# A two-layer graph network: the first two query tiles of layer 0 gathered together, both adjacency tiles transposed ahead

## The chip, the core and the metric

The kernel runs on one core of a Trainium2 chip. The metric is the device time of one execution in microseconds. The core has five engines with a queue each: TensorE (PE), VectorE (DVE), ScalarE (ACT), GpSimd (POOL) and SyncE (SP), which issues all DMAs here. Semaphores order them.

## What is computed

Two layers over 4096 nodes with 512 features, 8 heads of 64. Layer 0 is an additive graph attention; the origin's term is the same for a whole row of the softmax and cancels, so each node j has one weight per head, exp(t_j), and the layer is a masked weighted sum over the adjacency:

```
h = max(layernorm(x), 0)
mx = einsum('nf,hfd->hnd', h, W);  t = einsum('hnd,hd->hn', mx, a_dst)
attn = softmax(where(adj > 0, s_i + t_j, -inf))
x = x + concat_heads(einsum('hij,hjd->hid', attn, mx))
h = max(layernorm(x), 0)                    # layer 1: dot-product attention
atts = softmax(q k^T / 8 - 1e16 * (1 - max(adj, I)))
x = x + einsum('hqm,hmk,hko->qo', atts, v, Wo)
```

## The kernel before

The nodes lie in 32 tiles of 128 rows, in 8 blocks of 4 tiles. The part that matters here is the passage between two stages of layer 0.

**Nodes.** `block_a(g, ...)` exists on PE, DVE and ACT and works on one block: PE transposes the normalised rows and multiplies by W (four fp32 matmuls per node tile), ACT copies the product into `nodes` (semaphore `a_mx`), DVE copies the transposed rows for PE (`copy_ha`) and reduces the logits `tall` (`logits_a`).

**The weights.** After the last block DVE takes the extremes of the logits, POOL spreads them over the partitions, ACT makes `expt = exp(tall)`, and DVE weighs the nodes block by block: `weigh(g)` multiplies by the weight in place, ACT copies the result to fp16 (`emx_pair`, semaphore `b_hi`), and `rest(g)` writes the remainder as a second fp16 part (semaphore `b_low`). A flag in `wide_range`, read into a register of each engine, chooses between this form (two parts, the one that runs here) and one with three bf16 parts; PE's code of both forms is written out one behind the other.

**The gathering.** For each of 32 query tiles the adjacency rows (fp32) are loaded by SP in four chunks (`load_adj`), cast to bf16 by DVE (`cast_tile`, semaphore `c_cast`), transposed by PE (`transpose_adj`, eight 128x128 transposes per quarter, semaphore `c_tr`) and copied by ACT as fp8 into one of two buffers `adjt[:, u, :]` (`adjt_piece`, semaphore `c_adjt`). Then PE gathers, in 32 steps of two matmuls of 512 columns and one of 24: sums of the weighted nodes in `bank[u]`, denominators in `bank[2 + u]`. `attend(t, u, ...)` does one tile and transposes tile t + 1 quarter by quarter between its own quarters. `finish_tile(t, ...)` on DVE takes the diagonal out of `adjt` (`diag_made`), forms denominators, divides (`c_acc` frees the bank), adds x and stores statistics.

**What sets the order.** Every engine runs the order written in its own program; nothing is scheduled. PE: all blocks, the transposing of tile 0, a wait for `e_low`, then the tiles; only tile 0 waits for `b_low` group by group. DVE: `cast_tile(0)` ahead of block 6 (`NB - 2`), the last two blocks, the extremes, `cast_tile(1)`, the weighing, and then for each tile t `cast_tile(t + 2)` and `finish_tile(t)`. ACT: the blocks, `adjt_tile(0)`, `exp`, the fp16 copies, then `adjt_tile` of the others. SP, in a loop over pairs of tiles: `load_x(t + 1)`, `load_adj(t + 2)`, `store_adjt(t + 1)`, `store_diag(t)`, `store_x1(t)`; so the load of tile 3 is queued behind the stores of tile 0.

In the rows `score` and `bank` are PSUM banks, `wide` and `work` are two SBUF regions that hold different tiles in turn (`emx_pair`, `hta` in `wide`; `adjf`, `adjb`, `adjt`, `expt` in `work`).

Of the kernel before, what the change touches and what calls it, by code (L numbers as in the profile page):

```python
# [35 lines left out]
P = 128  # L36
N = 4096
D = 512
H = 8
HD = D // H  # L40
NT = N // P
# [3 lines left out]
NB = N // BLK  # L45
TB = BLK // P
CH = 4
# [24 lines left out]
def graph_layers(nc, x, adj, w0, a_dst, wk, wq, wv, wo, out):  # L72
    ctx = ExitStack()
    with ctx:
# [40 lines left out]
        adjt = part(work, 24 * KB, 8 * KB, FP8).rearrange("p (b n) -> p b n", b=2)  # L115
# [392 lines left out]
        def _(act):  # L508
# [17 lines left out]
            def block_a(g, more_stats, more, weights=()):  # L526
                if more_stats:
                    std_a(g + AHEAD)
                for j in range(TB):
                    t = g * TB + j  # L530
                    if more:
                        norm_a(g + 1, j)
                    if weights:

                        m = weights[j // 2]
                        if j % 2 == 0:
                            act.wait_ge(w_scale, 1)
                            nc.scalar.activation(wf[:, m, :], wf[:, m, :], ACT.Copy, scale=wscale[:, m:m + 1]).then_inc(w_scaled, 1)
                        else:
                            act.wait_ge(w_scaled, m + 1)  # L540
                            nc.scalar.copy(wsplit[:, m, 0, :], wf[:, m, :]).then_inc(w_hi, 1)
                    act.wait_ge(a_mm, 2 + t + 1)
                    settled(act)
                    nc.scalar.copy(nodes[:, bass.ds(t, 1), :].rearrange("p o d -> p (o d)"), bank[2 + j % 2]).then_inc(a_mx, 1)
# [8 lines left out]
            block_a(AHEAD + 2, True, True, (0, 1))  # L553
            block_a(AHEAD + 3, True, True, (2, 3))
            block_a(NB - 2, False, True)
            block_a(NB - 1, False, False)


            act.sem_inc(c_adjt, CH)

# [6 lines left out]
            def adjt_tile(n, u, i):  # L567
                act.wait_ge(c_mm, n + 1)
                act.wait_ge(diag_made, n + 1)
                act.wait_ge(adjt_out[u], 16 * (i + 1))  # L570
                for c in range(CH):
                    adjt_piece(n, u, c)

            adjt_tile(0, 0, 0)


            act.wait_ge(tsub_done, 1)
# [22 lines left out]
                    nc.scalar.copy(emx_pair[:, g * TB:(g + 1) * TB, 0, :], nodes[:, g * TB:(g + 1) * TB, :]).then_inc(b_hi, 1)  # L600


            with act.Fori(0, NT // 2 - 1) as i:
                adjt_tile(2 * i + 1, 1, i)
                adjt_tile(2 * i + 2, 0, i + 1)
            adjt_tile(NT - 1, 1, NT // 2 - 1)


            act.wait_ge(c_mv, NT)
# [81 lines left out]
        def _(dve):  # L691
# [49 lines left out]
            def block_a(g, more_stats, more, weights=()):  # L741
                if more_stats:
                    stats_a(g + AHEAD)
                for j in range(TB):
                    t = g * TB + j
                    if more or j < 2:
                        copy_ha(t + 2, j)
                    if j >= 2 and weights:
                        m = weights[j - 2]
                        nc.vector.tensor_reduce(wmax[:, m:m + 1], wf[:, m, :], AX.X, ALU.max,  # L750
                                                apply_absolute_value=True).then_inc(w_abs, 1)
                    logits_a(t, j)
                    if j == 0 and more_stats:
                        factors_a(g + AHEAD)

            def cast_tile(n):
                for c in range(CH):
                    dve.wait_ge(adj_in[c], 16 * (n + 1))
                    dve.wait_ge(c_tr, CH * n + c + 1)
                    nc.vector.tensor_scalar(adjb[:, c, :], adjf[:, c, :], 0.0, EDGE, ALU.is_gt, ALU.mult).then_inc(c_cast, 1)  # L760
# [26 lines left out]
                block_a(g, True, True)  # L787
            cast_tile(0)
            block_a(NB - 2, False, True)
            block_a(NB - 1, False, False)  # L790

            def norm_factors(n):
# [26 lines left out]
            nc.vector.reciprocal(mx_scale, mx_over).then_inc(b_seq, 1)  # L819
            dve.wait_ge(b_seq, 5)  # L820
            nc.vector.tensor_scalar(mx_over, mx_over, E_TOP, None, ALU.mult).then_inc(b_seq, 1)
            cast_tile(1)
            dve.wait_ge(exp_done, 1)

            def weigh(g):
# [241 lines left out]
        def _(pe):  # L1067
# [19 lines left out]
            def block_a(g, more):  # L1087

                for j in range(TB):
                    t = g * TB + j  # L1090
                    if more or j < 2:
                        transpose_a(t + 2, j + 2)
                    pe.wait_ge(a_ht, 2 + t + 1)
                    pe.wait_ge(a_mx, t + 1)
                    for c in range(FC):
                        last = nc.tensor.matmul(bank[2 + j % 2], hta[:, j % 2, c, :], w0_sb[:, c, :], start=c == 0, stop=c == FC - 1)  # L1096
                    last.then_inc(a_mm, 1)
# [3 lines left out]
            pe.wait_ge(w0_in, 16 * FC)  # L1101
            with pe.Fori(0, NB - 1) as g:
                block_a(g, True)
            block_a(NB - 1, False)


            def transpose_adj(n, c):
                pe.wait_ge(c_cast, CH + CH * n + c + 1)
                pe.wait_ge(c_adjt, CH * n + c + 1)
                for k in range(KC):  # L1110
                    last = nc.tensor.transpose(bank[4 + c].bitcast(BF16)[:, k * P:(k + 1) * P], adjb[:, c, k * P:(k + 1) * P], identb[:, :])  # L1111
                last.then_inc(c_tr, 1)

            for c in range(CH):
                transpose_adj(0, c)
            pe.wait_ge(e_low, 1)
            pe.wait_ge(e_zero, 1)

            def attend(t, u, first_tile, last_tile, emx_parts, e_parts, parts):
                pe.wait_ge(c_acc, t + 1)  # L1120
                for c in range(CH):
                    pe.wait_ge(c_adjt, CH + CH * t + c + 1)
                    settled(pe)
                    for k in range(c * KC, (c + 1) * KC):
                        first, last_k = k == 0, k == NT - 1
                        if first_tile and k % TB == 0:
                            pe.wait_ge(b_low, k // TB + 1)
                        w = adjt[:, u, k * P:(k + 1) * P]
                        for s in range(parts):
                            nc.tensor.matmul(bank[u], w, emx_parts[:, k, s, :], start=first and s == 0, stop=last_k and s == parts - 1)  # L1130
                        last = nc.tensor.matmul(bank[2 + u][:, 0:3 * H], w, e_parts[:, k, :, :].rearrange("p s h -> p (s h)"),  # L1131
                                                start=first, stop=last_k)
                    if c == CH - 1:
                        last.then_inc(c_mm, 1)
                    if not last_tile:
                        transpose_adj(t + 1, c)

            def attend_all(*how):
                for u in range(2):
                    attend(u, u, u == 0, False, *how)  # L1140
                with pe.Fori(1, NT // 2 - 1) as i:
                    for u in range(2):
                        attend(2 * i + u, u, False, False, *how)
                attend(NT - 2, 0, False, False, *how)
                attend(NT - 1, 1, False, True, *how)

            pe.wait_ge(b_flag, 1)
            is_wide = pe.value_load(wide_range[0:1, 0:1], min_val=0, max_val=1)
# [194 lines left out]
```

## Time and profile before

| | |
|---|---|
| three runs, median (lowest to highest) | 3018.15 us (3018.14 to 3018.78) |
| profiled execution | 3017.46 us |
| its span, first to last instruction | 3015.7 us |
| mean granted TensorE clock | 0.984 |
| busy: PE, DVE, ACT, POOL | 2873.2, 1967.7, 1826.2, 1745.4 us |

Times in the rows are us from the start of the span. The nodes of layer 0 end at about 163, the weighing runs to 205, the gathering to 715, and the rest is layer 1. A row of the timeline gives start, duration, engine, line and operation, output and inputs, the count of instructions merged into it, and in brackets the idle time ahead with what ended it.

### The profile page before, as it was taken

The page shows a single profiled execution, that of the slowest core. Times are in us where ns is not written, and L with a number is a line of the kernel's source. Part 1 is how long each engine was busy: PE and PEld are TensorE (multiplying, and loading weights), DVE is VectorE, ACT ScalarE, POOL GpSimd, SP SyncE. Part 2 cuts the span into 40 slices and gives each one's busy share as a digit, 9 for nine tenths or more (in the row PEclk, how much of TensorE's full clock was granted, in tenths as well). Part 3 has the DMA queues.
Part 4 walks back from the last instruction along what each step waited for, and adds up shares of the span by engine and source line. Part 5 has one row for each costly group of instructions (what it writes and reads, how often), then busy time and mean ns, then how long its engine had stood idle before and what let it go on. Part 6 is the DMA issues. An engine that isn't in the chain of part 4 may idle for free.

```text
span 3015.7 us, 51891 instructions
## 1 busy us (share of the span) xinstructions
PE 2873.2 (95%) x17712; PEld 1092.1 (36%) x17728; DVE 1967.7 (65%) x2226; ACT 1826.2 (61%) x1728; POOL 1745.4 (58%) x796
## 2 busy tenths in 40 slices
PE   7869999998999899999999999999999999999998
PEld 3435555554444323333323323323323332332332
DVE  7873333333444477777777777787776877787676
ACT  2442222222222378768868877886876886887785
POOL 0200000000222389879968978887987997898786
PEclk9989999999999899999999999999999999999999
DMA  7225555552000100100010010010010001001000
GB/s 212 87 82 199 187 202 185 193 200 95 29 31 36 60 4 8 39 25 5 29 40 5 18 40 11 8 40 25 5 44 25 5 26 37 11 12 37 26 1 22
DMA packets 95144, 176.63 MB, mean 59 GB/s; under 512 B 27728, under 2 KB 44112, under 8 KB 93904
## 3 DMA queue, kind: packets, MB, share of 16 engines
q1 hardware_dynamic: 94928, 173.83, 16.9%
q8 instruction: 126, 2.06, 0.3%
q14 instruction: 90, 0.74, 0.1%
HBM read 127.14 MB, written 46.66 MB: 58 GB/s over the span
## 4 chain that ended last, share of the span: by engine, by line
PE 83%; DVE 6%; issue 5%; POOL 2%; ACT 2%; DMA 1%; SPq 0%; DVEq 0%; ACTq 0%; POOLq 0%
PE bank L1259 26%; PE score L1223 20%; PE score L1130 15%; PE score L1187 6%; PE score L1237 5%; PE score L1175 3%; PE score L1243 3%; DVE work L1040 2%; POOL work L504 2%; ACT score L673 1%; PE score L1096 1%; PE bank L1111 1%; PE bank L1268 1%; PE score L1111 1%; DVE wide L980 1%
## 5 line engine op out<-in xcount | busy, mean ns | idle before, releaser
L504 POOL TENSOR_TENSOR work<-work 128x1024 f32<-128x1024 f32 x672 | 1583.5, 2356 | 192.7 <-DVE work L1040 146.0
L673 ACT ACTIVATE score<-score,small 128x1024 f32<-128x1024 f32 x1024 | 1185.5, 1174 | 322.7 <-PE score L1223 302.8
L1040 DVE TENSOR_TENSOR work<-score,wide 128x1024 f32<-128x1024 f32 x736 | 883.7, 1220 | 157.8 <-ACT score L673 128.5
L1223 PE MATMUL score<-wide 64*128 64x512 f16 x6144 | 760.5, 378 | 52.2 <-DVE work L1040 45.2
L1259 PE MATMUL bank<-work,nodes 128*64 128x512 f32 x2944 | 736.5, 604 | 11.1 <-DVE work L1040 11.0
L486 POOL TENSOR_TENSOR wide<-wide 128x512 bf16 (+1 forms) x64 | 66.4, 1039 | 782.2 <-issue 588.8
L1223 PEld LDWEIGHTS score<-wide 64*128 64x128 f16 x6144 | 254.5, 94 | 719.0 <-issue 233.7
L1130 PE MATMUL score<-wide,work 128*128 128x512 f16 x2048 | 490.6, 380 | 22.8 <-issue 15.1
L990 DVE SCALAR_TENSOR_TENSOR work<-score,work 128x1024 f32<-128x1024 f32 x256 | 313.2, 1223 | 218.8 <-ACT score L673 218.7
L672 ACT ACTIVATE wide<-score,small 128x1024 f32<-128x1024 f32 x288 | 346.7, 1204 | 103.4 <-PE score L1237 82.3
L1259 PE MATMUL bank<-wide,nodes 128*64 128x512 f32 x1152 | 297.0, 594 | 0.0
L1259 PEld LDWEIGHTS bank<-work,nodes 128*64 128x64 f32 x2944 | 187.9, 137 | 294.9 <-issue 206.3
L760 DVE TENSOR_SCALAR work<-work 128x1024 bf16<-128x1024 f32 x128 | 88.1, 694 | 283.6 <-DMA work<-in_adj_dram 194.2
L1187 PE MATMUL score<-wide,work 128*128 128x512 f16 x768 | 175.9, 383 | 5.2 <-POOL wide L486 4.4
L1237 PE MATMUL score<-wide,work 128*64 128x512 fp8e4 x1152 | 179.7, 392 | 0.0
L564 ACT ACTIVATE work<-bank 128x1024 fp8e4<-128x1024 bf16 x64 | 65.4, 1024 | 188.2 <-PE bank L1111 188.2
L1131 PE MATMUL score<-work 128*128 128x24 f16 x1024 | 179.1, 175 | 0.0
L1130 PEld LDWEIGHTS score<-wide,work 128*128 128x128 fp8e4 x2048 | 129.3, 96 | 133.3 <-issue 18.6
L564 ACT ACTIVATE work<-score 128x1024 fp8e4<-128x1024 bf16 x64 | 65.2, 1023 | 185.0 <-PE score L1111 185.0
L1131 PEld LDWEIGHTS score<-work 128*128 128x128 fp8e4 x1024 | 98.4, 96 | 124.5 <-issue 3.3
L500 POOL TENSOR_TENSOR work<-work 128x1024 f32<-128x1024 f32 x32 | 75.6, 2364 | 116.9 <-DVE work L997 103.5
L1259 PEld LDWEIGHTS bank<-wide,nodes 128*64 128x64 f32 x1152 | 81.6, 137 | 164.6 <-issue 164.6
(114 smaller groups left out, 1785.9 us busy)
## 6 DMA issues: line engine op xcount, KB each, us to landing
work<-in_adj_dram SPq DMA_DIRECT2D x128, 512.0 KB, 6.0
adjt_dram<-work SPq DMA_DIRECT2D x32, 512.0 KB, 2.7
wide<-adjt_dram SPq DMA_DIRECT2D x32, 512.0 KB, 3.4
nodes<-in_x_dram SPq DMA_DIRECT2D x8, 1024.0 KB, 13.4
work<-in_x_dram SPq DMA_DIRECT2D x32, 256.0 KB, 2.7
x_dram<-nodes SPq DMA_DIRECT2D x32, 256.0 KB, 2.0
q_dram<-wide SPq DMA_DIRECT2D x32, 256.0 KB, 2.0
wide<-q_dram SPq DMA_DIRECT2D x32, 256.0 KB, 2.8
```

The lines of the kernel that those rows point to most:

```text
L504: nc.gpsimd.tensor_tensor(pool_sum, pool_sum, prob[:, shared_place(k) % PB, :, :], ALU.add).then_inc(pool_added, 1)
L564: nc.scalar.activation(adjt[:, u, c * CW:(c + 1) * CW], bank[4 + c].bitcast(BF16), ACT.Copy, saturate=False).then_inc(c_adjt, 1)
L672: nc.scalar.activation(own_prob[place % OB], sc, ACT.Exp, bias=neg_shift, scale=alpha).then_inc(own_exp, 1)
L673: nc.scalar.activation(sc, sc, ACT.Exp, bias=neg_shift, scale=alpha).then_inc(s_exp, 1)
L990: nc.vector.scalar_tensor_tensor(out=own_sum, in0=sc, scalar=float(EDGE_BYTE), in1=own_sum, op0=ALU.mult, op1=ALU.add).then_inc(p_masked, 1)
L1040: nc.vector.tensor_tensor(prob[:, place % PB, :, :].rearrange("p h (t n) -> p h t n", t=TB), score[at % SB][:, :, :].rearrange("p h (t n) ...
L1130: nc.tensor.matmul(bank[u], w, emx_parts[:, k, s, :], start=first and s == 0, stop=last_k and s == parts - 1)
L1131: last = nc.tensor.matmul(bank[2 + u][:, 0:3 * H], w, e_parts[:, k, :, :].rearrange("p s h -> p (s h)"), start=first, stop=last_k)
L1187: last = nc.tensor.matmul(bank[4 + idx % 2], w[:, ws, c, pair * P:(pair + 1) * P], htd[:, u, hs, c, :], start=n == 0, stop=n == len(PRODUC ...
L1223: last = nc.tensor.matmul(score[buf][:, e, :], keys[rows, ks, r, kt * P:(kt + 1) * P], qs[r][rows, s, :], start=n == 0, stop=n == 2 and kt ...
L1237: last = nc.tensor.matmul(score[buf][cols, e, :], blocker[:, cols], mask_float[:, :, kt, :], start=False, stop=True)
L1259: last = nc.tensor.matmul(bank[6][e * HD:(e + 1) * HD, :], nodes[:, kt, (2 * r + e) * HD:(2 * r + e + 1) * HD], p[:, e, :], start=kt == 0, ...
```

## The change

On PE, DVE and ACT alike the transposing of both first tiles comes ahead of the weighing: tile 0 between the last two node blocks, tile 1 behind the last one. `attend_two` then gathers tiles 0 and 1 in turn within each group of four node tiles, waiting once per group for `b_low`; between the two tiles of the last group it transposes tile 2. `attend` keeps the other tiles; its steps are now in `gather`. On DVE `cast_tile(1)` moves from ahead of the weighing to ahead of the last block. On ACT the loop over tiles starts at tile 2, and tile 1's copies stand ahead of `exp`. SP is as it was.

```diff
@@ ACT
             block_a(NB - 2, False, True)
-            block_a(NB - 1, False, False)
...
             adjt_tile(0, 0, 0)
+            block_a(NB - 1, False, False)
+            adjt_tile(1, 1, 0)
...
-            with act.Fori(0, NT // 2 - 1) as i:
-                adjt_tile(2 * i + 1, 1, i)
-                adjt_tile(2 * i + 2, 0, i + 1)
-            adjt_tile(NT - 1, 1, NT // 2 - 1)
+            with act.Fori(1, NT // 2) as i:
+                for u in range(2):
+                    adjt_tile(2 * i + u, u, i)
@@ DVE
             block_a(NB - 2, False, True)
+            cast_tile(1)
             block_a(NB - 1, False, False)
...
-            cast_tile(1)
             dve.wait_ge(exp_done, 1)
@@ PE
             with pe.Fori(0, NB - 1) as g:
                 block_a(g, True)
-            block_a(NB - 1, False)
...
             for c in range(CH):
                 transpose_adj(0, c)
+            block_a(NB - 1, False)
+            for c in range(CH):
+                transpose_adj(1, c)
             pe.wait_ge(e_low, 1)
...
-            def attend(t, u, first_tile, last_tile, emx_parts, e_parts, parts):
+            def gather(u, k, emx_parts, e_parts, parts):
+                first, last_k = k == 0, k == NT - 1
+                w = adjt[:, u, k * P:(k + 1) * P]
+                for s in range(parts):
+                    nc.tensor.matmul(bank[u], w, emx_parts[:, k, s, :], start=first and s == 0, stop=last_k and s == parts - 1)
+                return nc.tensor.matmul(bank[2 + u][:, 0:3 * H], w, e_parts[:, k, :, :].rearrange("p s h -> p (s h)"),
+                                        start=first, stop=last_k)
+
+            def attend_two(*how):
+
+                pe.wait_ge(c_acc, 2)
+                pe.wait_ge(c_adjt, CH + CH * 2)
+                for g in range(NB):
+                    pe.wait_ge(b_low, g + 1)
+                    for u in range(2):
+                        for k in range(g * TB, (g + 1) * TB):
+                            last = gather(u, k, *how)
+                        if g == NB - 1:
+                            last.then_inc(c_mm, 1)
+                            if u == 0:
+                                for c in range(CH):
+                                    transpose_adj(2, c)
+
+            def attend(t, u, last_tile, *how):
                 pe.wait_ge(c_acc, t + 1)
...
             def attend_all(*how):
-                for u in range(2):
-                    attend(u, u, u == 0, False, *how)
+                attend_two(*how)
```

PE's program around the last node block, before. L1084 are transposes of node rows, L1096 the product with W, L1111 the transposing of an adjacency tile (16 instructions are two quarters), L1148 the read of the flag:

```order
L1102 COMPARE_AND_BRANCH
L1084 MATMUL score<-identf,wide 128x128 x4
L1096 MATMUL score<-wide 128x512 x4
L1084 MATMUL score<-identf,wide 128x128 x4
L1096 MATMUL score<-wide 128x512 x12
L1111 MATMUL score<-identb,work 128x128 x16
L1111 MATMUL bank<-identb,work 128x128 x16
L1148 TENSOR_LOAD wide_range
```

The same place now (the lines are 1083, 1095, 1109 and 1164):

```order
L1101 COMPARE_AND_BRANCH
L1109 MATMUL score<-identb,work 128x128 x16
L1109 MATMUL bank<-identb,work 128x128 x16
L1083 MATMUL score<-identf,wide 128x128 x4
L1095 MATMUL score<-wide 128x512 x4
L1083 MATMUL score<-identf,wide 128x128 x4
L1095 MATMUL score<-wide 128x512 x12
L1109 MATMUL score<-identb,work 128x128 x16
L1109 MATMUL bank<-identb,work 128x128 x16
L1164 TENSOR_LOAD wide_range
```

Tile 0's 32 transposes have moved ahead of the last block's four products, and tile 1's stand where tile 0's were.

DVE's program between the extremes and the first `weigh`, before. L815 writes the flag, L821 ends the scales, L760 is `cast_tile(1)`, L839 the read of the flag:

```order
L812 TENSOR_REDUCE small<-small 128x1
L814 TENSOR_SCALAR small<-small 128x1
L815 TENSOR_SCALAR wide_range<-small 128x1
L817 TENSOR_SCALAR small<-ext_all 128x1
L819 RECIPROCAL small<-small 128x1
L821 TENSOR_SCALAR small<-small 128x1
L760 TENSOR_SCALAR work<-work 128x1024 x4
L839 TENSOR_LOAD wide_range
```

The same place now:

```order
L812 TENSOR_REDUCE small<-small 128x1
L814 TENSOR_SCALAR small<-small 128x1
L815 TENSOR_SCALAR wide_range<-small 128x1
L817 TENSOR_SCALAR small<-ext_all 128x1
L819 RECIPROCAL small<-small 128x1
L821 TENSOR_SCALAR small<-small 128x1
L838 TENSOR_LOAD wide_range
```

The cast is gone from here; it now stands directly ahead of the copy `copy_ha` for node tile 30.

## Rows read from the trace of the kernel before

**Rows 1.** The page's part 4: the chain that ended last, shares by engine

```profile
PE 83%; DVE 6%; issue 5%; POOL 2%; ACT 2%; DMA 1%; SPq 0%; DVEq 0%; ACTq 0%; POOLq 0%
```

**Rows 2.** Stretches: length, busy us (instructions) per engine, PEclk, DMA share, GB/s

```profile
130.00:160.80 30.80, 29.91 (x85) 13.74 (x84) 23.82 (x35) 7.41 (x13) 3.10 (x1) 1.00 0.40 145
...
177.90:182.30 4.40, 4.38 (x15) 1.63 (x16) 4.40 (x3) 1.90 (x1) 0.00 (x0) 0.50 0.02 4
...
189.90:193.10 3.20, 3.20 (x19) 1.62 (x15) 3.20 (x2) 1.53 (x1) 0.00 (x0) 0.51 0.00 0
...
208.50:224.90 16.40, 16.40 (x132) 8.74 (x130) 5.93 (x13) 4.09 (x4) 0.00 (x0) 1.00 0.55 194
224.90:715.20 490.30, 490.30 (x3811) 260.24 (x3808) 173.67 (x384) 120.97 (x118) 0.00 (x0) 1.00 0.52 185
```

**Rows 3.** Timeline of PE, from the last node products to tile 2

```profile
150.07 10.46 PE L1096 MATMUL score<-wide 128*128 128x512 f32 x24
160.83 1.05 PE L1111 MATMUL score<-identb,work 128*128 128x128 bf16 x16 [0.29 <-ACTq L559]
161.72 1.06 PE L1111 MATMUL bank<-identb,work 128*128 128x128 bf16 x16
177.92 1.01 PE L1130 MATMUL score<-wide,work 128*128 128x512 f16 x2 [15.14 <-issue]
...
179.68 1.01 PE L1130 MATMUL score<-wide,work 128*128 128x512 f16 x2
...
189.33 0.60 PE L1130 MATMUL score<-wide,work 128*128 128x512 f16 x2 [2.48 <-DVE wide L833]
...
224.88 0.59 PE L1130 MATMUL score<-wide,work 128*128 128x512 f16 x2
```

**Rows 4.** Timeline of DVE: reductions, casts, weighing, tiles 0 and 1

```profile
147.87 0.68 DVE L738 TENSOR_REDUCE work<-wide 128x8 f32<-128x512 f32 x1
...
166.32 2.50 DVE L760 TENSOR_SCALAR work<-work 128x1024 bf16<-128x1024 f32 x4
168.74 2.35 DVE L829 SCALAR_TENSOR_TENSOR nodes<-nodes,small,work 128x2048 f32<-128x2048 f32 x1
...
173.59 2.29 DVE L833 TENSOR_TENSOR wide<-nodes,wide 128x2048 f16<-128x2048 f32 x1
...
200.38 4.50 DVE L833 TENSOR_TENSOR wide<-nodes,wide 128x2048 f16<-128x2048 f32 x2
...
205.47 1.90 DVE L760 TENSOR_SCALAR work<-work 128x1024 bf16<-128x1024 f32 x3 [0.36 <-DVE loops L871]
...
209.29 0.28 DVE L878 TENSOR_TENSOR diag<-work,loops 128x128 uint8<-128x128 uint8 x1
209.49 0.18 DVE L880 TENSOR_REDUCE small<-score 128x8 f32<-128x24 f32 x1
...
217.47 0.69 DVE L760 TENSOR_SCALAR work<-work 128x1024 bf16<-128x1024 f32 x1 [4.27 <-DMA work<-in_adj_dram]
220.35 0.69 DVE L760 TENSOR_SCALAR work<-work 128x1024 bf16<-128x1024 f32 x1 [2.19 <-DMA work<-in_adj_dram]
221.64 0.69 DVE L760 TENSOR_SCALAR work<-work 128x1024 bf16<-128x1024 f32 x1 [0.60 <-DMA work<-in_adj_dram]
...
225.69 0.28 DVE L878 TENSOR_TENSOR diag<-work,loops 128x128 uint8<-128x128 uint8 x1
...
235.37 0.69 DVE L760 TENSOR_SCALAR work<-work 128x1024 bf16<-128x1024 f32 x1 [5.41 <-DMA work<-in_adj_dram]
```

**Rows 5.** Timeline of ACT: the weights' exponential

```profile
166.75 0.51 ACT L578 ACTIVATE work<-work,small 128x256 f32<-128x256 f32 x1
```

**Rows 6.** Timeline of SP: issuing the adjacency loads of tiles 1 and 3

```profile
135.53 2.13 SPq L297 DMA_DIRECT2D work<-in_adj_dram  x4
...
213.32 2.34 SPq L297 DMA_DIRECT2D work<-in_adj_dram  x4
```

**Rows 7.** Landing of 20 adjacency loads (line 297), issued 135.5 to 248.1

```profile
DMA to landing us min/median/max: 3.9/5.8/7.4
```

More of the change, by code:

```diff
@@ L1124, in attend @@
                     for k in range(c * KC, (c + 1) * KC):
[L1125 to L1132, printed above, removed]
+                        last = gather(u, k, *how)
                     if c == CH - 1:
@@ L1138, in attend_all @@
             def attend_all(*how):
-                for u in range(2):
-                    attend(u, u, u == 0, False, *how)
+                attend_two(*how)
                 with pe.Fori(1, NT // 2 - 1) as i:
                     for u in range(2):
-                        attend(2 * i + u, u, False, False, *how)
-                attend(NT - 2, 0, False, False, *how)
-                attend(NT - 1, 1, False, True, *how)
+                        attend(2 * i + u, u, False, *how)
+                attend(NT - 2, 0, False, *how)
+                attend(NT - 1, 1, True, *how)
             pe.wait_ge(b_flag, 1)
```

## The prediction

> **What bounds the kernel now.** I began with the chain of waits [rows 1]: TensorE (PE) carries 83% of it, so only what moves PE's own stream moves the end. The table by stage [rows 2] then shows where PE isn't full. From 224.90 to 715.20 us, the gathering of tiles 2 to 31, PE is busy without a break at full clock; the tile just before, 208.50 to 224.90, likewise, 16.40 us. A tile is 32 steps (three matmuls on one block of 128 nodes) and four pieces of transposing; 16 transposes follow one another in 0.89 us (160.83 to 161.72) [rows 3], so a piece of 8 takes 0.45 and a step (16.40 - 4 x 0.45) / 32 = 0.456 us. Anything that makes tile 2 start earlier than its 224.88 [rows 3] therefore reaches the end one for one, as long as the stream behind it stays full.
>
> Ahead of that PE is not full. It ends the nodes at 160.53 (150.07 + 10.46), transposes tile 0 in 160.83 to 162.78, and then waits 15.14 us for the first gathering matmul at 177.92. VectorE (DVE) explains the rest [rows 4]: it weighs group by group, each `weigh` and `rest` together 4.47 us ((200.38 - 173.59) / 6), until 204.88. PE needs 4 x 0.456 = 1.8 us of that for one tile, so it waits at every group, as at 189.33 for 2.48 us; in two of those stretches the granted clock is the low level, 1.2 GHz (0.50 and 0.51) [rows 2], and a step takes 0.88 us (two steps from 177.92 to 179.68) [rows 3]. Tile 0 is held to that pace, and all of tile 1 comes after it. ScalarE (ACT) matters at one place: its `exp` ends at 167.26 [rows 5], and the weighing starts 1.48 us later.
>
> **The change, part by part.**
>
> *Both tiles in each group.* PE now does 8 steps, 3.65 us, per group of 4.47 us. Tile 1 moves into waits that are there anyway; that is the gain, and it is bounded by DVE's last `rest`.
>
> *Two transposings ahead.* Tile 0 is transposed before the last node block, tile 1 after it. The 32 transposes ahead of the block cost PE 1.95 us (160.83 to 162.78). PE's node stream has almost no waits there (29.91 of 30.80 us busy) [rows 2], so nothing hides them: the nodes end about 1.95 us later. Behind them tile 1 takes exactly the place that tile 0 had, on PE and on ACT (four copies, then `exp`), so `exp` ends at about 169.2. ACT's four copies of tile 0 fall where ACT waits for PE's 3.6 us matmuls, and cost nothing.
>
> *`cast_tile(1)` moved.* It stood between the scales and the weighing, 166.32 to 168.82. Its removal looks like 2.5 us, but the weighing needs `exp`, and behind that DVE's load of the flag and the branch; it began 1.48 us after `exp`, where the cast also ended. I count 0.1 us at most. At the new place the cast begins behind the last reduction of block 6, 147.87 + 0.68 = 148.55, takes 2.5 us, and delays the copy for node tile 30, which PE wants at about 155.4 (the transposes and node tiles 28 and 29 stand before). Covered by over 3 us. It also needs tile 1's load: issued 135.53 to 137.66 [rows 6], at worst 7.4 us to land [rows 7], so by 145.1; covered by 3.4 us.
>
> *DVE's end.* The weighing runs 1.95 us later: the last `rest` but one ended at 200.38 + 2.29 = 202.67 and now at 204.6, the last at 206.85.
>
> *PE's catching up.* If PE starts at 177.92 + 1.95 = 179.9 and the clock stays low for the 4.4 us that it did [rows 2], five steps go at 0.88 and three at 0.456: group 0 ends at 185.7, and with 3.65 us each group 5 at 204.0. So PE is waiting again when group 6 is ready at 204.6. Were the whole of group 0 at the low clock, it would be 0.6 us late. Then: group 6 to 208.25; four steps of tile 0 to 210.1; four pieces of tile 2's transposing, 1.8 us, to 211.9 (`cast_tile(2)` starts at 205.47 + 1.95 = 207.4 and is through at 209.9); four steps of tile 1 to 213.75. **Tile 2 starts at 213.75 instead of 224.88: 11.1 us.** Its other needs hang on tile 0's end at 210.1 and are short: one copy of ACT for its first quarter, and on DVE a reduction, a reciprocal and two products that free tile 0's bank (`c_acc`), the head of the chain costed next.
>
> *What is late next.* Tile 2's first quarter is followed by the transposing of tile 3, which wants its adjacency cast. That chain starts with tile 0's end and does not shrink: from the denominators of tile 0 (209.49) through x1, SP's stores and the load issued at 213.32 [rows 6] to the first cast of tile 3 it takes 217.47 - 209.49 = 7.98 us [rows 4]. Before there were 11 us to spare, as tile 1 lay between. Now: 210.2 + 7.98 = 218.2, cast ended 218.9, while PE wants it at 213.75 + 3.65 = 217.4. **A new wait of 1.5 us.** Nearest rows for its bounds: at the odd tile the way from the diagonal to the first cast was 9.68 us (225.69 to 235.37) against 8.18 (209.29 to 217.47), 1.5 us more; and the store of tile 2's transposed adjacency now meets these loads, since its data are ready by 214.6. Half a megabyte at the stage's 194 GB/s [rows 2] is 2.7 us. From below: if DVE or PE reach tile 0's end 1 us sooner, the wait is about 0. So 0 to 5.7 us, and I take 1.5, since the row of the same place in the loop gives it. What speaks for the low end: SP issues that store behind the four loads. The Trainium skill, "DMA: Bandwidth & Descriptors", section "Queues, rings and completion order", says that on each DMA engine descriptors are consumed in ring order; by it the store takes nothing from the loads and the 2.7 us fall away, and the wait would be 1.5 to 3.0; no row of this trace has a store right behind such loads, so the range doesn't use it.
>
> *Tile 4.* The chunks of tile 3 come 2.9, 1.3 and about 1.3 us apart [rows 4], the last cast ends at 224.3, tile 1's diagonal follows, and 9.68 us later tile 4's first cast, ended at 234.7. PE wants it at 218.9 + 0.45 + 3 x 4.10 + 3.65 = 235.3. A margin of 0.6 us only, no wait by these rows. From tile 5 on the chain's round of about 14.5 us falls behind PE's 16.4 and the margin grows.
>
> **Sum.** 11.1 - 1.5 = 9.6 us earlier. The profiled execution took 3017.46 us (span 3015.7, 1.8 around it); 9.6 less is 3007.9. It lies 0.7 under the median of the three runs, 3018.15, so the forecast is **3008.6 us**. What 0.2% means here: 6 us, about what a measurement of this kernel can tell from no change.
>
> **Rivals.**
>
> *A, no new wait* (loads of tile 3 in time): the whole 11.1 us, 3007.0. Speaks for it: only 1.5 us are missing. Against: the chain from 209.49 to 217.47 has no slack in it that the change touches. 0.12.
>
> *B, the adjacency loads become the bound for a while*: the wait at tile 3 is 4 to 5.7 us and the 0.6 us at tile 4 are gone: a gain of 5 to 7, 3011 to 3013.2. For: the odd row's 1.5 us, the store among the loads. Against: the store is issued last. 0.15, half of it on either side of 0.2%.
>
> *C, slower: PE keeps the low clock for the pair.* All 64 steps at 0.88 us and the pieces at 0.89 from 179.9: 179.9 + 56.3 + 3.6 = 239.8, tile 2 15 us later than before, 3033. It decides from 11.1 / 0.42 = 26 steps beyond the first five on. For: the stretch fell to 1.2 GHz again and again. Against: the falls came after waits of 2.5 us, and the waits will be 4.47 - 3.65 = 0.8 at most; the nodes' stream, with waits of about that length, held 1.00 [rows 2]. 0.05 for slower, 0.02 more for just eating the gain.
>
> *D, the pair does not start with the weighing*: tile 1's transposing, or the cast ahead of it, comes late (covers 3 and 3.4 us above), everything behind shifts by it, and of the gain less than 6 us are left: 3012 to 3018. 0.06.
>
> **Chances.** Forecast (3006.5 to 3011) 0.60, A 0.12, B 0.15, C 0.07, D 0.06. Faster by over 0.2%: 0.60 + 0.12 + 0.08 + some of D's edge = 0.81; within 0.2%: 0.07 + 0.02 + 0.05 = 0.14; slower 0.05. The range goes from rival A less 2 us (the low clock falls elsewhere behind a shifted start; 4.4 us at 1.2 GHz are worth 2.2) to rival B's end plus 1: 3005.0 to 3014.0, leaving out C and part of D.
>
> **What would show it.** DVE's first `weigh` at about 170.7 and last `rest` ending at about 206.9; PE's waits inside the pair only from group 6 on and at full clock after the first 5 us; tile 0's end near 210 and tile 2's first step near 213.8; one wait of PE on DVE's cast (`c_cast`) of 1 to 2 us in front of tile 3's first transposes; the last gathering matmul at about 705.6 instead of 715.2; after it the same as before. Wrong would be: waits on the cast at tile 4 and later, a granted clock of 0.5 beyond 186, a weighing later than 171, or a difference that arises behind 715.

## The result and the profile after

The changed kernel takes 3010.51 us (median of 14 runs, 3004.18 to 3013.73) against 3018.24 us (14 runs, 3016.44 to 3021.0) for the kernel before: a ratio of 0.997, 95% interval 0.9962 to 0.9978. By the medians it is 7.7 us less; by the interval 6.6 to 11.5 us less. The forecast was 3008.6, with a range from 3005.0 to 3014.0.

| | before | after |
|---|---|---|
| profiled execution, us | 3017.46 | 3012.99 |
| its span, us | 3015.7 | 3011.2 |
| mean granted TensorE clock | 0.984 | 0.986 |
| busy PE, DVE, us | 2873.2, 1967.7 | 2872.9, 1969.0 |

The profiled execution is only 4.5 us shorter, and 3.28 us that it lost are not the change's: ahead of the first changed instruction the nodes are already late. Node tile 27's products began at 142.33 in the kernel before and begin at 145.61 here. Three views of the kernel after show where such time goes (columns of a timeline: start, duration, engine, line and operation, output and inputs, count, idle time ahead).

PE, a node tile that took 5.37 us instead of the usual 3.60 (the granted clock was 0.67 there; the same tile took 3.67 us at 1.00 in the kernel before):

```profile
75.85 5.37 PE L1095 MATMUL score<-wide 128*128 128x512 f32 x8
```

DVE, three of the products behind the logits:

```profile
97.92 0.69 DVE L732 TENSOR_TENSOR wide<-nodes,wide 128x512 f32<-128x512 f32 x1 [2.91 <-ACT nodes L544]
100.90 4.10 DVE L732 TENSOR_TENSOR wide<-nodes,wide 128x512 f32<-128x512 f32 x1
106.72 4.49 DVE L732 TENSOR_TENSOR wide<-nodes,wide 128x512 f32<-128x512 f32 x1
```

POOL, in the same stretch:

```profile
100.37 4.09 POOL L473 TENSOR_TENSOR wide<-wide 128x2048 f16<-128x2048 f32 x1 [10.73 <-ACT wide L541]
106.59 4.07 POOL L473 TENSOR_TENSOR wide<-wide 128x2048 f16<-128x2048 f32 x1 [2.13 <-ACT wide L541]
```

A DVE product of 0.69 us that starts while POOL subtracts ends 0.54 to 0.55 us after POOL does (104.46 to 105.00, 110.66 to 111.21): it waits for the whole instruction. The Trainium skill, "SBUF — State Buffer", section "SBUF: two separate sides", says that an operation of VectorE with two SBUF inputs and one of GpSimd that reads SBUF take a shared port as an exclusive lock for the whole instruction; these rows agree. How often a product falls there changes from run to run, and with it the start of everything behind. So the experiments are read by two differences inside one trace as well: from the end of the nodes to the first `weigh`, and from there to the last gathering matmul.

PE after, from the last node tiles on:

```profile
149.50 1.05 PE L1109 MATMUL score<-identb,work 128*128 128x128 bf16 x16 [0.29 <-ACTq L557]
150.39 1.06 PE L1109 MATMUL bank<-identb,work 128*128 128x128 bf16 x16
151.28 0.60 PE L1083 MATMUL score<-identf,wide 128*128 128x128 f32 x4
...
155.60 10.46 PE L1095 MATMUL score<-wide 128*128 128x512 f32 x24
165.90 1.06 PE L1109 MATMUL score<-identb,work 128*128 128x128 bf16 x16
...
180.83 1.01 PE L1124 MATMUL score<-wide,work 128*128 128x512 f16 x2 [12.98 <-DVE wide L832]
...
198.60 0.60 PE L1124 MATMUL score<-wide,work 128*128 128x512 f16 x2 [0.50 <-DVE wide L832]
203.06 0.60 PE L1124 MATMUL score<-wide,work 128*128 128x512 f16 x2 [0.65 <-DVE wide L832]
207.53 0.60 PE L1124 MATMUL score<-wide,work 128*128 128x512 f16 x2 [0.65 <-DVE wide L832]
213.02 1.05 PE L1109 MATMUL score<-identb,work 128*128 128x128 bf16 x16
...
216.64 0.59 PE L1124 MATMUL score<-wide,work 128*128 128x512 f16 x2
...
222.65 0.62 PE L1109 MATMUL score<-identb,work 128*128 128x128 bf16 x8 [2.21 <-DVE work L759]
...
223.57 1.01 PE L1124 MATMUL score<-wide,work 128*128 128x512 f16 x2
...
227.05 0.59 PE L1124 MATMUL score<-wide,work 128*128 128x512 f16 x2
...
710.42 0.59 PE L1124 MATMUL score<-wide,work 128*128 128x512 f16 x2
```

To be seen: the pair (tiles 0 and 1, gathered in turn) starts as soon as the first group is weighed and, in groups 4 to 6, waits 0.5 to 0.65 us where [rows 3] had 2.48; tile 2 starts at 216.64, which is 213.36 when the 3.28 us are taken off, against 224.88 [rows 3]; then one wait of 2.21 us for tile 3's cast; and behind it four steps, 223.57 to 227.05, that take 3.48 us instead of 4 x 0.456 = 1.82. The table by stretches (length, busy us of PE, PEld, DVE, ACT and POOL with their instructions, granted clock, DMA share, GB/s) shows the clock of those steps:

```profile
180.80:186.00 5.20, 5.17 (x17) 1.94 (x18) 5.20 (x3) 1.90 (x1) 0.00 (x0) 0.50 0.03 6
186.00:214.80 28.80, 27.00 (x196) 13.54 (x195) 27.95 (x23) 10.53 (x7) 0.00 (x0) 1.00 0.01 1
...
223.50:227.00 3.50, 3.50 (x13) 1.26 (x12) 1.61 (x3) 0.00 (x0) 0.00 (x0) 0.51 0.86 321
...
239.50:710.80 471.30, 471.30 (x3664) 250.34 (x3663) 168.32 (x372) 115.86 (x113) 0.00 (x0) 1.00 0.53 185
```

The clock fell to 1.2 GHz (0.51) 0.9 us behind the end of that wait; from 239.5 to the end of the gathering PE is as full as it was in [rows 2]. DVE and SP show why the cast was late:

```profile
151.74 2.49 DVE L759 TENSOR_SCALAR work<-work 128x1024 bf16<-128x1024 f32 x4
...
173.54 2.35 DVE L828 SCALAR_TENSOR_TENSOR nodes<-nodes,small,work 128x2048 f32<-128x2048 f32 x1 [1.61 <-issue]
...
205.19 4.48 DVE L832 TENSOR_TENSOR wide<-nodes,wide 128x2048 f16<-128x2048 f32 x2
210.28 2.50 DVE L759 TENSOR_SCALAR work<-work 128x1024 bf16<-128x1024 f32 x4 [0.36 <-DVE loops L870]
...
213.21 0.18 DVE L879 TENSOR_REDUCE small<-score 128x8 f32<-128x24 f32 x1 [0.23 <-PE score L1125]
221.82 0.69 DVE L759 TENSOR_SCALAR work<-work 128x1024 bf16<-128x1024 f32 x1 [4.89 <-DMA work<-in_adj_dram]
...
236.45 0.69 DVE L759 TENSOR_SCALAR work<-work 128x1024 bf16<-128x1024 f32 x1 [4.79 <-DMA work<-in_adj_dram]
```

```profile
215.74 0.34 SPq L325 DMA_DIRECT2D x_dram<-nodes  x1
...
217.04 2.34 SPq L297 DMA_DIRECT2D work<-in_adj_dram  x4
219.62 0.37 SPq L312 DMA_DIRECT2D adjt_dram<-work  x1
```

SP issues the load of tile 3 only behind the store of tile 0's result, at 217.04; the first chunk is cast at 221.82, 4.78 us later (4.15 in [rows 4, 6]). PE had wanted it at 220.44 (222.65 - 2.21).

### The profile page after: what moved, and what is told of

Same layout as the page of the kernel before. It is cut to its first block, busy times and chain, and to the rows that moved or that the text cites. A ratio compares the mean times of both kernels' runs of the same rounds, so it can differ in the third digit from the quotient of the medians.

```text
span 3011.2 us, 51885 instructions
## 1 busy us (share of the span) xinstructions
PE 2872.9 (95%) x17728; PEld 1090.8 (36%) x17728; DVE 1969.0 (65%) x2226; ACT 1826.4 (61%) x1728; POOL 1745.5 (58%) x796
## 4 chain that ended last, share of the span: by engine, by line
PE 83%; DVE 6%; issue 5%; POOL 2%; ACT 2%; DMA 1%; SPq 0%; DVEq 0%; ACTq 0%; POOLq 0%
PE bank L1275 27%; PE score L1239 21%; PE score L1124 14%; PE score L1203 6%; PE score L1253 5%; PE score L1191 3%; PE score L1259 3%; POOL work L504 2%; DVE work L1039 2%; PE score L1095 2%; ACT score L672 1%; PE bank L1284 1%; PE score L1109 1%; PE bank L1109 1%; DVE nodes L828 1%
## 5 line engine op out<-in xcount | busy, mean ns | idle before, releaser
L562 ACT ACTIVATE work<-bank 128x1024 fp8e4<-128x1024 bf16 x64 | 65.2, 1024 | 180.0 <-PE bank L1109 180.0
```

The costliest lines, as they stand in the source:

```text
L562: nc.scalar.activation(adjt[:, u, c * CW:(c + 1) * CW], bank[4 + c].bitcast(BF16), ACT.Copy, saturate=False).then_inc(c_adjt, 1)
```

## The experiments

The theory: what the change gains is the pair's; what it misses of the 11.1 us is the late load of tile 3, a wait and the low clock behind it, and the early transposing ahead of the weighing. Its rivals: the gain is the moved cast's and the early transposing's; or the missing time lies in the gathering itself. All kernels compute the whole reference; two of them add work whose result is overwritten. In the table, "nodes to weigh" runs from the end of the last node product to the first `weigh`, "weigh to end" from there to the start of the last gathering matmul, both of the profiled execution. In the kernels that transpose early (after, e1, e2, e6, e7, e8) the nodes end 2.24 us later for it, which stands in neither column. Each ratio is to runs of the kernel before made alongside, whose medians were 3018.24 (after), 3019.04 (e1, e2, e3, e6) and 3019.28 us (e4, e5, e7, e8).

| kernel | median us | ratio to before (95%) | nodes to weigh | weigh to end |
|---|---|---|---|---|
| before | 3018.24 | 1 | 8.21 | 545.90 |
| after | 3010.51 | 0.997 (0.9962 to 0.9978) | 7.48 | 536.88 |
| e1, load of t + 3 ahead | 3006.68 | 0.9963 (0.9949 to 0.9977) | 7.46 | 532.85 |
| e2, no pair | 3017.05 | 0.9996 (0.9987 to 1.0005) | 7.47 | 544.19 |
| e3, transposing not early | 3008.89 | 0.9968 (0.9957 to 0.998) | 8.19 | 534.77 |
| e4, e3 and e1 | 3004.54 | 0.9952 (0.9939 to 0.9964) | 8.20 | 532.85 |
| e5, before and e1 | 3018.57 | 0.9997 (0.9988 to 1.0006) | 8.20 | 545.89 |
| e6, load of t + 2 later | 3214.88 | 1.0656 (1.0636 to 1.0675) | 7.88 | 737.27 |
| e7, matmuls in the wait | 3010.55 | 0.9965 (0.9952 to 0.9978) | 7.48 | 534.79 |
| e8, transposes in the wait | 3011.16 | 0.9968 (0.9957 to 0.9979) | 7.47 | 534.86 |

**e1: the load that is late goes ahead.** SP issues the adjacency of tile t + 3 right behind `load_x(t + 1)`, so that of tile 3 no longer stands behind the stores of tile 0. The core of the edit:

```diff
@@ SP
+            for c in range(CH):
+                load_adj(2, c)
...
                 load_x(t + 1, 1 - u)
-                    for c in range(CH):
-                        load_adj(t + 2, c)
+                if more:
+                    for c in range(CH):
+                        load_adj(t + 3, c)
                 store_adjt(t + 1, 1 - u)
```

> SP issues tile t + 3's adjacency loads directly behind load_x(t + 1), ahead of the stores of tiles t + 1 and t; nothing else differs from the changed kernel. My theory: the changed kernel lost 2.2 us to the wait for tile 3's cast and about 1.8 us to the low clock that followed it. Tile 3's loads are then issued when tile 2 is cast, some 4 to 6 us earlier, the wait of PE on the cast in front of tile 3 is gone, and so is the fall of the clock behind it: about 4 us less than the changed kernel, near 3006.5. Rival: the shortfall against the forecast is only scatter of the node stage, and the wait is hidden later: no difference, 3010.5. Second rival: loads that start together with the casts take more from the others than they give, 3011 or more.

Measured: 3006.68 us. SP issues tile 3's load while the pair still runs, DVE casts it well ahead, and PE has no wait and no fall of the clock. SP, DVE and the stretches of PE:

```profile
208.23 2.34 SPq L297 DMA_DIRECT2D work<-in_adj_dram  x4
```

```profile
213.99 1.29 DVE L767 TENSOR_SCALAR work<-work 128x1024 bf16<-128x1024 f32 x2
```

```profile
209.90:703.70 493.80, 493.80 (x3854) 262.92 (x3852) 178.51 (x396) 123.72 (x121) 0.00 (x0) 1.00 0.59 190
```

PE takes tile 3's first quarter at 217.31, after the cast of 213.99. From `weigh` to the end 4.03 us are gone: the 2.21 us of the wait and 3.48 - 1.82 = 1.66 us of low clock make 3.87. The term is the load's, both parts of it.

**e2: everything but the pair.** Both transposings early and the cast moved, but tile 0 alone keeps step with the weighing and tile 1 follows.

```diff
@@ PE
+            def attend_first(*how):
...
+                for k in range(NT):
+                    if k % TB == 0:
+                        pe.wait_ge(b_low, k // TB + 1)
+                    last = gather(0, k, *how)
...
-                attend_two(*how)
+                attend_first(*how)
+                attend(1, 1, False, *how)
```

> Both transposings stay ahead of the weighing and the cast of tile 1 stays at its new place, but PE gathers tile 0 alone with the waits for b_low and then tile 1, as the kernel before did. My theory: the gain is the pair's; without it tile 0 ends at the pace of DVE, some 2 us later than before for the 1.95 us of transposes in the node stream, and tile 1's 16.4 us come after it; tile 0's own stretch no longer holds tile 1's transposes, which had lain in waits anyway. About 1 to 2 us slower than before, 3019 to 3020. Rival: the gain comes from moving the transposes and the cast out of the weighing, and the pair adds little: about 3011 to 3013.

Measured: 3017.05 us, no difference from before that can be told. PE waits at the groups as it did before:

```profile
187.22 0.60 PE L1124 MATMUL score<-wide,work 128*128 128x512 f16 x2 [2.20 <-DVE wide L832]
191.68 0.60 PE L1124 MATMUL score<-wide,work 128*128 128x512 f16 x2 [2.48 <-DVE wide L832]
...
196.15 0.60 PE L1124 MATMUL score<-wide,work 128*128 128x512 f16 x2 [2.48 <-DVE wide L832]
...
197.15 1.02 PE L1124 MATMUL score<-wide,work 128*128 128x512 f16 x2
...
200.61 1.03 PE L1124 MATMUL score<-wide,work 128*128 128x512 f16 x2 [1.55 <-DVE wide L832]
```

So the moved cast and the early transposing are not the gain; the pair is. I had priced this kernel 1 to 2 us over the kernel before and it came out level: the early transposing costs its 1.5 us (2.24 - 0.73) ahead of `weigh`, but 1.7 us come back behind it (544.19 against 545.90). Of these, 0.45 are the last piece of tile 1's transposing, which tile 0 no longer carries behind the last `rest`. The other 1.25 are the clock's: in the kernel before tile 0's steps from 203.68 to 207.12 ran at the low level (0.61 over 202.7 to 207.1), here the last two groups run at 1.00.

**e3: the pair without the early transposing.** PE and ACT transpose and copy tile 0 behind the nodes as before, `cast_tile(1)` is back ahead of the weighing, and tile 1 is transposed while DVE weighs the first groups.

```diff
@@ ACT
-            adjt_tile(0, 0, 0)
             block_a(NB - 1, False, False)
-            adjt_tile(1, 1, 0)
+            adjt_tile(0, 0, 0)
...
+                adjt_piece(1, 1, 0)
+                adjt_piece(1, 1, 1)
...
+                    if g in (1, 2):
+                        adjt_piece(1, 1, g + 1)
@@ PE
                     for u in range(2):
+                        if u == 1 and g % 2 == 0:
+                            pe.wait_ge(c_adjt, CH + CH + g // 2 + 1)
```

> The pair stays, the early transposing is undone: tile 0 is transposed behind the last block as before, tile 1's cast is where it was, and ACT copies tile 1's quarters behind exp, between its first fp16 copies; PE waits for them quarter by quarter. My theory: the transposes in the node stream cost 1.95 us and are not needed for the pair, so the weighing starts 1.9 us earlier and tile 2 too; the wait for tile 3's cast stays as it is. About 2 us less than the changed kernel, 3008.5. Rival: ACT's copies now sit in front of its fp16 copies and delay DVE's rest, or the cast ahead of the weighing costs its 2.5 us: 3010.5 to 3013.

Measured: 3008.89 us, 1.6 less than after, with intervals that overlap; the trace is plainer. The nodes' end comes 2.24 us sooner and the first `weigh` 0.7 later behind it, so 1.5 us are saved ahead of `weigh`. PE's first matmul now waits for ACT, and in front of tile 3 the wait is there, but the clock holds behind it. The 2.1 us less from `weigh` to the end are not counted as this edit's: the shorter wait and the clock give them, as in one more execution of the changed kernel itself (a2 below). The rows:

```profile
177.01 1.01 PE L1128 MATMUL score<-wide,work 128*128 128x512 f16 x2 [6.71 <-ACT work L562]
...
217.03 0.62 PE L1114 MATMUL score<-identb,work 128*128 128x128 bf16 x8 [1.76 <-DVE work L763]
```

```profile
217.00:221.00 4.00, 3.97 (x31) 2.18 (x32) 1.39 (x2) 0.00 (x0) 0.00 (x0) 1.00 0.95 320
```

**e4: e3 with e1's order on SP.** Its diff is the two above.

> The two edits that each helped, together: tile 1 transposed in the shadow of the weighing, and SP's loads ahead of its stores. My theory: they are independent terms, the first 1.5 to 1.8 us at the start of the weighing, the second the whole wait for tile 3's cast with what the clock makes of it. No wait of PE in front of tile 3, tile 2 begins as in the run with tile 1 in the shadow: 13 to 13.5 us less than before from the end of the nodes to the end of the gathering, about 3005. Rival: they share a term (an earlier tile 2 only waits longer for its loads): like the better of the two, 3006.7.

Measured: 3004.54 us, 0.9952 of the kernel before, the lowest median of all; its interval still touches that of after. `weigh` to the end is 532.85, to the hundredth that of e1, and the nodes' end is without the 2.24 us: the two losses of the change are separate and both avoidable.

**e5: the kernel before with e1's order.** The same edit on SP; its core:

```diff
@@ SP, kernel before
-                        load_adj(t + 2, c)
+                        load_adj(t + 3, c)
```

> The kernel before with SP's loads ahead of its stores, nothing else. My theory: before, PE wanted tile 3's cast some 9 to 11 us after it was there, so earlier loads find no wait to take away: within 1 us of before. Rival: the earlier loads help by themselves, whatever the pair does: about 4 us less than before, as they gave on the changed kernel.

Measured: 3018.57 us, 545.89 from `weigh` to the end, as before. The late load costs nothing while tile 1 stands between; the change made it a bound.

**e6: the load later.** `load_adj(t + 2)` goes behind `store_adjt(t + 1)`.

```diff
@@ SP
                     load_x(t + 1, 1 - u)
+                    store_adjt(t + 1, 1 - u)
                     for c in range(CH):
                         load_adj(t + 2, c)
-                    store_adjt(t + 1, 1 - u)
```

> SP issues the loads of tile t + 2 behind the store of tile t + 1 instead of ahead of it; nothing else differs from the changed kernel. In the steady loop that store is ready well before, so only the first tiles feel it. My theory: tile 3's loads come about 1.3 us later and share the queue with half a megabyte, about 1.5 us more, so the wait of 2.2 us on tile 3's cast grows to 4 to 5 us and goes to the end one for one: 3012.5 to 3013.5. Rival, the wait is hidden later: 3010.5, no difference.

Measured: 3214.88 us, some 200 us beyond what I had expected. I had misread the loop: that store waits for the last copy of tile t + 1, which ends with tile t, so each tile's load was late, not tile 3's alone. PE's waits (what waits, what ends the wait; us in total, times, the longest) and a stretch of the gathering:

```profile
PE score L1109 <- DVE work L759: 130.0, 29, 5.0
```

```profile
260.00:900.00 640.00, 518.57 (x3509) 263.63 (x3507) 163.77 (x361) 112.82 (x110) 0.00 (x0) 0.87 0.39 134
```

It is no test of the size of one wait. It does show what a load behind that store does, tile after tile: PE waits 130.0 us in 29 waits of at most 5.0, and the granted clock is down to 0.87; from `weigh` to the end it is 200.4 us more than in after, so about 73 us go with the clock (200.4 - 130.0 + 2.2, the wait of after). And it shows the clock behind a wait 29 times: behind each of them, 3.71 to 5.0 us long, there are steps whose two wide matmuls take 1.01 us and more instead of 0.59.

**e7 and e8: the wait filled.** PE does nine matmuls (e7) or 36 transposes of the identity (e8) in front of tile 3's first transposes, into a bank that is overwritten later. The wait is then no idle time, but it ends no sooner.

```diff
@@ PE, attend
+                    if filler and c == 0:
+                        pe.wait_ge(c_adjt, CH * (t + 1) + c + 1)
+                        for k in range(9):
+                            nc.tensor.matmul(bank[4], adjt[:, u, k % KC * P:(k % KC + 1) * P], how[0][:, k % KC, 0, :], start=True, stop=True)
```

```diff
@@ the same place in e8
+                        for k in range(36):
+                            nc.tensor.transpose(bank[4].bitcast(BF16)[:, k % KC * P:(k % KC + 1) * P], identb[:, :], identb[:, :])
```

> The changed kernel with nine added matmuls of 512 columns into tile 3's still free bank, between tile 2's first quarter and tile 3's transposes, where PE waits 2.2 us; their results are overwritten. Tiles 2 and 3 stand outside the loop for that. The added work lasts about 1.9 us and so fits the wait. My theory: the low clock of 3.5 us right behind the wait comes from the wait; with PE busy the clock stays at the high level, and from tile 2's first step to tile 3's it takes 18.6 us instead of 20.4. In the median 1 to 1.8 us less than the changed kernel. Rival: the clock falls there for another reason (or the fall is chance): low clock again, same 20.4 us; and if the added work does not fit, up to 2 us more.

> As the run with added matmuls, but with 36 transposes of the identity, 2.0 us, in the same place. Theory that transposes keep the clock up as matmuls do: high clock behind the wait, 18.6 us. Rival, that they do not count as work for the clock: it falls as in the changed kernel, 20.4 us.

Measured: 3010.55 and 3011.16 us, where the totals can't show 2 us: in e7's profiled execution alone the nodes ended 1.66 us later than after's. From `weigh` to the end both save 2.0 to 2.1 us against after, and the clock behind is full. PE, DVE's first cast of tile 3 and the stretch behind, e7:

```profile
221.94 2.10 PE L1155 MATMUL score<-wide,work 128*128 128x512 f16 x9
223.88 0.61 PE L1109 MATMUL score<-identb,work 128*128 128x128 bf16 x8
```

```profile
222.73 0.69 DVE L759 TENSOR_SCALAR work<-work 128x1024 bf16<-128x1024 f32 x1 [4.14 <-DMA work<-in_adj_dram]
```

```profile
223.90:228.00 4.10, 4.10 (x34) 2.19 (x33) 1.39 (x2) 0.00 (x0) 0.00 (x0) 1.00 0.91 328
```

and e8:

```profile
218.44 2.17 PE L1155 MATMUL score<-identb 128*128 128x128 bf16 x36
```

```profile
219.64 0.69 DVE L759 TENSOR_SCALAR work<-work 128x1024 bf16<-128x1024 f32 x1 [4.56 <-DMA work<-in_adj_dram]
```

```profile
220.50:224.50 4.00, 4.00 (x33) 2.11 (x31) 1.39 (x2) 0.00 (x0) 0.00 (x0) 1.00 0.98 335
```

That does not show that the filling kept the clock up, because in both executions the cast came sooner than in after. Without the added work PE's wait would have been 1.47 us in e7: PE is done with its steps at 222.09, the cast ends at 223.42, and in after the transposes began 0.14 us behind the cast's end. In e8 it would have been 1.89 us (218.58 and 220.33). With nothing filled, the clock held behind waits of 1.51 (a2, below) and 1.76 us (e3). So e7's gap was too short for the test, and e8's lies between 1.76 us, which held, and 2.21, which fell.

That the low clock comes with PE's idling rests on other runs: e1 has no wait and no fall, and e6 has a fall behind each of its 29 waits. More traffic of the loads is not what lowers it: the DMA share was 0.86 in after and a1, where the clock fell, and 0.91 to 0.98 in e3, e7, e8 and a2, where it held.

**The kernels once more.** Two more executions of the change and one of the kernel before.

> The changed kernel as it is, a second look. My theory: the node stage ends anywhere between 160 and 166 us (the early transposes taken out), as it did over the runs so far, and does so whatever kernel it is; from the first weigh to the last gathering matmul the time is fixed, 536.9 us if the clock falls behind the wait for tile 3's cast and 1.8 to 2 less if not. Rival: that stretch varies as much as the node stage, and the terms read from single traces mean little.

> A third look at the changed kernel: again 536.9 or about 535 us from the first weigh to the last gathering matmul, by the clock behind the wait; the wait itself 1.5 to 2.5 us.

> The kernel before, a second look: 545.9 us from the first weigh to the last gathering matmul, as in its first trace; the node stage ends somewhere between 160 and 166 us.

Measured: 3010.1, 3007.48 and 3024.19 us. The two of the change differ at one row each. a1:

```profile
218.70 0.62 PE L1109 MATMUL score<-identb,work 128*128 128x128 bf16 x8 [2.28 <-DVE work L759]
```

```profile
218.70:223.00 4.30, 4.30 (x24) 2.03 (x25) 1.59 (x3) 0.00 (x0) 0.00 (x0) 0.64 0.86 314
```

a2:

```profile
220.05 0.62 PE L1109 MATMUL score<-identb,work 128*128 128x128 bf16 x8 [1.51 <-DVE work L759]
```

```profile
220.00:224.00 4.00, 3.95 (x31) 2.16 (x32) 1.32 (x2) 0.00 (x0) 0.00 (x0) 1.00 0.98 324
```

`weigh` to the end is 536.93 in a1, 534.54 in a2 and 545.90 in the kernel before, both times. Between a2 and after lie 2.34 us: 0.70 of wait and 1.64 for the clock. The 3024.19 us of the kernel before arise ahead of that: its nodes ended at 164.95, 4.4 us later than at first, and the other 2.3 us behind the gathering.

## Why the prediction was right, and where it was not

The direction, the mechanism and the place of the loss were right; one term of the sum was mis-sized. Where a time of after is set beside the forecast's, it is given less the 3.28 us; times of rows stand as in the rows.

- **Tile 2 starts at 213.75 instead of 224.88: 11.1 us.** Measured 213.36, 11.5 us. Tile 0 ended at 213.02 - 3.28 = 209.74 (predicted 210.1), the last `rest` at 205.19 + 4.48 - 3.28 = 206.39 (206.85). e2 shows that the pair is what brings it.
- **What is late next: a new wait of 1.5 us.** This is the step that failed, by its size. The wait was 2.21 us in the profiled execution (2.28 and 1.51 in the two others), and behind the longer ones PE's clock fell, which the step did not price at all: 1.66 us more. Measured 3.87 us instead of 1.5; e1 takes the whole away. The path was right: from tile 0's denominators to the issue of the load it took 3.83 us as before (213.21 to 217.04; 209.49 to 213.32). What was longer is the way from issue to cast, 4.78 us against 4.15; it was 4.84 in a1 and 4.08 in a2. The lower bound given for the wait, about 0 if tile 0 ended 1 us sooner, did not follow: the load's chain and PE's want both start at tile 0's end, so both move with it. The prediction had said that a granted clock of 0.5 beyond 186 would speak against it, and it did, at one place. With -11.5 + 3.87 the sum is -7.65 us; the trace has -7.50 at the last gathering matmul (710.42 - 3.28 against 714.64), and the medians say -7.7. That these lie so close is in part luck: in a2, with the wait of 1.51 us and no fall of the clock, the same difference comes to 9.84 us, near the 9.6 of the forecast.
- **The early transposes, 1.95 us with nothing to hide them.** They put the nodes' end 2.24 us later: 149.50 to 151.28 is 1.78, and the wait on ACT's queue ahead 0.46 (0.29 of idle time, and 0.17 by which the next instruction otherwise overlaps the last). But that wait no longer stands behind the nodes, and with the cast gone from there `weigh` came 1.52 us later in all. e3 confirms it from the other side.
- **`cast_tile(1)`, 0.1 us at most.** `weigh` began 1.48 us after `exp`, and now 1.21 (173.54, with `exp` in 171.82 to 172.33): the removal was worth 0.27. At its new place (151.74) it delayed nobody, since PE's stream of node products from 155.60 is unbroken.
- **PE waits in the pair from group 6 on.** It waited from group 4 on, since it started earlier than predicted: 180.83, within 0.2 us of the release of `b_low`, where before it began 2.04 us after it (177.92 against 173.59 + 2.29) [rows 3, 4]. That moved nothing, as group 6 still starts when DVE's last `rest` but one releases it (207.53). The low clock held for 5.2 us; 4.4 had been counted. Why the first matmul lost those 2 us before and not now is open. It is not the pair: e2, without it, starts 0.2 us behind the release too (178.43).
- **The store behind the loads.** It was held against the range that it might take 2.7 us from them. The median of the four loads' times from issue to landing was 6.6 us with the store behind them and 6.6 at the same place in the kernel before, without it. By the ring order that the Trainium skill, "DMA: Bandwidth & Descriptors", section "Queues, rings and completion order", states, the store takes nothing; these times agree. The forecast said that no row of its trace had a store right behind such loads; the trace had one, of 1024 KB to `w_dram` at 137.72, behind tile 1's loads, which took a median of 5.7 us.
- **Tile 4, a margin of 0.6 us.** No wait: its first cast ended at 237.14 and PE wanted it at 240.72. The margin is larger mainly because PE was later by the loss at tile 3.
- **The rivals.** A, no new wait, would have been right but for the order of SP: e1 and e4 are that case. B's price, 4 to 5.7 us, came close to the loss in size, but by another way: one wait of 2.21 us and the clock behind it, with the loads a bound at tile 3 alone. C (the low clock for the whole pair) did not come: 186.0 to 214.8 is at 1.00. D did not come either.

## What to carry to other kernels

Work that is moved into another engine's shadow takes with it the slack of whatever ran alongside it: here the load of tile 3 had 10.4 us to spare (its first cast ended at 218.16 [rows 4], and PE transposed it at 228.53, the row below), and the gain of 11.5 us was cut by a third because nobody issued that load earlier. So follow each queue from the new start to its next need, price a wait of TensorE by its length and by the clock behind it, and move the load, which cost nothing by itself (e5) and was worth 4 us here (e1). And work that prepares the pair belongs where the engine waits anyway (e3), not ahead of the chain.

```profile
228.53 0.61 PE L1111 MATMUL score<-identb,work 128*128 128x128 bf16 x8
```

## What the runs showed of the hardware

- Behind one wait of 2.21 or 2.28 us of TensorE in an otherwise full stream the clock went to 1.2 GHz for some four steps (some 1.65 us lost), and it was low behind each of e6's 29 waits of 3.71 to 5.0 us; behind 1.51 and 1.76 us it held. The length of one wait does not settle it: in e2 it held behind waits of 2.20 and 2.48 us (187.22, 191.68), fell behind the next one of 2.48 (196.15) and was still low after a further 1.55 (200.61). Whether work put into such a gap keeps the clock up stays open: the gaps that e7 and e8 filled were 1.47 and 1.89 us.
- A VectorE product of 0.69 us takes 4.1 to 4.5 us when it meets a 4.07 us subtraction on GpSimd. With a clock that fell in the nodes' stream in one execution and not in the other, the end of the nodes lies between 159.8 and 165.5 us over the 13 traces (the 2.24 us of early transposes taken off), in unchanged code. The time behind the last gathering matmul, unchanged as well, lies between 2298.7 and 2303.4 us. These two make the spread of the totals, and are why 2 us are told from the traces here and not from the medians.
